# Sliding-window attention on one core: score products cut into 32x64 tiles, values of four batches in one burst

**Trace summary.** The page is one execution under the profiler, slowest core; times in us unless marked ns, Lnnn a source line. Parts: engine busy times, 40 slices in busy tenths (PEclk is TensorE's granted clock), DMA queues, the critical chain, the costliest instruction groups (busy, mean ns, idle before and its releaser), DMA issues.

```text
span 117.8 us, 3188 instructions
## 1 busy us (share of the span) xinstructions
PE 106.8 (91%) x926; PEld 79.4 (67%) x926; DVE 91.9 (78%) x270; ACT 83.1 (71%) x295; POOL 68.3 (58%) x70
## 2 busy tenths in 40 slices
PE   6999999999999956668798999999999999999970
PEld 2453676789988824657676786887777878877550
DVE  5597999897789997598678798688997766865741
ACT  4008748567886998575898697896878987979510
POOL 8557677767763077777777777677777710000000
PEclk9999999999999999999999999999999999999999
DMA  3998669744587221321222122121313320000102
GB/s 81 419 361 232 248 179 222 229 130 125 147 245 228 77 77 26 93 64 46 77 55 68 38 68 72 33 68 44 100 38 81 89 60 0 24 29 0 45 0 89
DMA packets 11696, 12.69 MB, mean 108 GB/s; under 512 B 5777, under 2 KB 9530, under 8 KB 11552
## 3 DMA queue, kind: packets, MB, share of 16 engines
q1 hardware_dynamic: 8176, 5.58, 16.8%
q0 software_dynamic: 3072, 4.87, 15.1%
q10 hardware_dynamic: 432, 2.05, 4.4%
HBM read 13.65 MB, written 2.52 MB: 137 GB/s over the span
## 4 chain that ended last, share of the span: by engine, by line
PE 51%; DMA 13%; ACT 11%; issue 11%; DVE 10%; POOL 2%; SPq 0%; POOLq 0%; ACTq 0%; DVEq 0%
PE bank L1052 10%; PE bank L975 5%; PE bank L1108 5%; PE bank L1033 5%; PE bank L1050 4%; PE bank L1091 4%; DMA cst<-const 3%; PE bank L960 3%; PE bank L1076 3%; DMA w_rows<-early 3%; DMA hist<-new_rows,patch_idx 3%; PE bank L1068 3%; ACT early L518 3%; DMA early<-w_rows 2%; PE bank L1029 2%
## 5 line engine op out<-in xcount | busy, mean ns | idle before, releaser
L413 POOL DMA_INDIRECT hist<-new_rows,patch_idx x32 | 33.3, 1041 | 9.8 <-issue 9.2
L518 ACT ACTIVATE early<-bank,negmax 128x160 f32<-128x160 f32 x64 | 24.6, 390 | 10.8 <-DVE negmax L788 9.5
L399 POOL DMA_INDIRECT hist<-cache,hist_idx x22 | 21.6, 981 | 7.7 <-issue 6.4
L1052 PE MATMUL bank<-early,qbd 128*128 128x160 f32 x128 | 22.6, 299 | 0.0
L788 DVE TENSOR_REDUCE negmax<-bank 128x2 f32<-128x320 f32 x32 | 15.7, 489 | 8.1 <-PE bank L1052 6.9
L1052 PEld LDWEIGHTS bank<-early,qbd 128*128 128x128 f32 x128 | 19.4, 192 | 0.6
L508 ACT COPY early<-bank 128x384 f32<-128x384 f32 (+2 forms) x36 | 15.8, 442 | 0.8 <-issue 0.5
L518 ACT ACTIVATION_READ_ACCUMULATOR early<-bank,negmax 128x1 f32 x64 | 12.6, 197 | 0.0
L405 POOL DMA_INDIRECT qkv<-new_rows,patch_idx x8 | 8.4, 1050 | 7.0 <-DMA new_rows<-qkv 4.8
L1033 PE MATMUL bank<-cst,early 128*128 128x128 f32 x64 | 12.3, 274 | 0.0
L1029 PE MATMUL bank<-cst,hist 128*128 128x128 f32 x32 | 8.9, 279 | 2.9 <-DMA hist<-new_rows,patch_idx 2.8
(11 more groups left out here) (156 smaller groups left out, 218.4 us busy)
## 6 DMA issues: line engine op xcount, KB each, us to landing
hist<-cache SPq DMA_DIRECT2D x80, 16.0 KB
early<-xT ACTq DMA_DIRECT2D x1, 1024.0 KB, 7.0
out<-junk SPq DMA_DIRECT2D x8, 128.0 KB
new_rows<-qkv SPq DMA_DIRECT2D x3, 256.0 KB, 2.6
low_sb<-low SPq DMA_DIRECT2D x2, 320.0 KB, 4.4
Wqkv_sb<-WqkvT ACTq DMA_DIRECT2D x1, 512.0 KB, 4.9
hist<-new_rows,patch_idx POOLq DMA_INDIRECT x32, 2.5
cst<-const ACTq DMA_DIRECT2D x1, 468.0 KB, 3.9
```

The lines of the kernel that those rows point to most:

```text
L399: nc.gpsimd.indirect_dma_start(hist[:, b, :], None, cache, bass.IndirectOffsetOnAxis(ap=hist_idx[:, b:b + 1].bitcast(U32), axis=0)).then_i ...
L413: nc.gpsimd.indirect_dma_start(hist[:, b, :], None, new_rows[0:rows], bass.IndirectOffsetOnAxis(ap=patch_idx[:, b:b + 1].bitcast(U32), axi ...
L518: nc.scalar.activation(Pr[:, n % 8, h, :], S_ps[n % 2][:, h, :], ACT.Exp, bias=negmax[:, n % 4, h:h + 1], accum_out=esum[:, g % 2, HH * j ...
L1052: last = nc.tensor.matmul(S_ps[n % 2][:, h, :], qbd[:, g % 2, BT * h + j, :, :].rearrange("p g t -> p (g t)"), ring[:, n % 8, HH * WINDOW: ...
```

**Old kernel.**

| | before |
|---|---|
| time, median of 3 (range) | 120.14 us (119.83 to 121.18) |
| profiled execution: its own time / span | 119.78 / 117.8 us |
| TensorE matmul busy | 106.8 us (91%), 926 matmuls |
| VectorE busy | 91.9 us (78%) |
| ScalarE busy | 83.1 us (71%) |
| GpSimd busy | 68.3 us (58%) |
| chain that ended last | TensorE 51%, DMA 13%, ScalarE 11%, issue 11%, VectorE 10% |

**Task.**

```python
x = x + L0(x); x = x + L1(x); x = x + L2(x)          # projections and token mixing
q, k, v = rms/rope(x @ Wq.T), rms/rope(x @ Wk.T), x @ Wv.T     # 8 query heads, 4 key heads, head width 32
# new keys and values are written into the cache blocks; then, per batch, over the window of 128:
scores = einsum('bghtd,bgsd->bghts', q, k_all) * SCALE
p = softmax(where(allowed, scores, -inf))
o = einsum('bghts,bgsd->bghtd', p, v_all)
x = x + o @ Wo.T
```

**Modification.** Queries are no longer spread into a block-diagonal tile: one VectorE copy moves the four batches' transposed queries into `queries`. Each score product becomes four products of 32 rows x 64 columns of weights, one per key head, in two row halves of two PSUM banks; the mask becomes two products of 160 columns. The new keys' transpose and copy join the step (TensorE, ScalarE). Values of a tile's four batches are issued in one burst, directly behind a batch's scores. Value sums, query transposes and output rows share bank 7, with waits on one another. The normalising sums use two 64-column products. The transposes of `x3` go two tiles at a time and all their copies to VectorE. Ahead of the loop, the keys' rotation and store come in four parts, not five; ScalarE does the diagonals of the mixing tables before the mask preparations; TensorE does the block look-ups after `z`.

```diff
-K_PARTS = (slice(0, 2), slice(2, 4), slice(4, 6), slice(6, 7), slice(7, 8))
+K_PARTS = (slice(0, 2), slice(2, 4), slice(4, 6), slice(6, 8))
...
-        S_ps = [bank[i][:, 0:HH * KEYS].rearrange("p (h k) -> p h k", h=HH) for i in (0, 1)]
...
+        S_ps = [two.rearrange("p (q k) -> p q k", q=2)[:, :, 0:KEYS] for two in (two_banks[0][:, :], two_banks[1][:, :])]
+        step_ps = [bank[4], bank[5]]
...
+        O_ps = bank[7][:, 0:BT * HH * T].rearrange("p (b n) -> p b n", b=BT)
+        qT_ps = bank[7][:, 0:HH * P].rearrange("p (h k) -> p h k", h=HH)
+        res_ps = bank[7][:, HH * P:HH * P + D]
...
             # ScalarE, step_out
+                if m % BT == 2 and m + 2 < B:
+                    first = (m + 2) % 8
+                    nc.scalar.copy(ring[:, first:first + BT, STEP_W:],
+                                   step_ps[m % 2][:, STEP_W:STEP_W + P].rearrange("p (b t) -> p b t", b=BT))
...
             # ScalarE
-            def qbd_out(g):
...
-                for j in range(G // 2, G):
-                    rows = slice(HD * j, HD * j + HD)
-                    last = nc.scalar.copy(qbd[rows, g % 2, :, j, :],
-                                          bank[2][rows, 0:HH * P].rearrange("p (n t) -> p n t", t=T))
...
             # VectorE (its own qbd_out and new_keys_out go)
+            def queries_out(g):
...
+                nc.vector.tensor_copy(queries[:, g % 2, :, :, :].rearrange("p j h t -> p h j t"),
+                                      qT_ps.rearrange("p h (j t) -> p h j t", j=BT)).then_inc(v_queries, 1)
...
             # TensorE, scores
-                nc.tensor.matmul(S_ps[n % 2], sel_sb[:, j, :], free(bad[:, g, :], (0, HH), (1, KEYS)), start=True, stop=False)
-                for h in range(HH):
-                    last = nc.tensor.matmul(S_ps[n % 2][:, h, :], qbd[:, g % 2, BT * h + j, :, :].rearrange("p g t -> p (g t)"),
-                                            ring[:, n % 8, HH * WINDOW:], start=False, stop=(h == HH - 1))
+                for q in range(2):
+                    nc.tensor.matmul(S_ps[n % 2][:, q, :], sel_sb[:, j, :], bad[:, g, :], start=True, stop=False)
+                for k in range(G):
+                    rows = slice(HD * k, HD * k + HD)
+                    half = slice(HH * T * (k % 2), HH * T * (k % 2) + HH * T)
+                    last = nc.tensor.matmul(S_ps[n % 2][half, k // 2, :], queries[rows, g % 2, j, :, :].rearrange("p h t -> p (h t)"),
+                                            ring[rows, n % 8, HH * WINDOW:], start=False, stop=True)
...
             # TensorE, values (before: one batch a call, new_values behind the fourth)
+            def values(g):
...
+                pe.wait_ge(a_step, BT * g + 8)
+                if g >= 1:
+                    pe.wait_ge(v_res, g)
+                pe.wait_ge(v_queries, min(g + 3, TILES))
+                for j in range(BT):
+                    n = BT * g + j
+                    for k in range(G):
+                        cols = slice(HH * T * k, HH * T * k + HH * T)
+                        nc.tensor.matmul(O_ps[HD * k:HD * k + HD, j, :], hist[:, n, KW + HD * k:KW + HD * k + HD],
+                                         ring[:, (n + 4) % 8, cols], start=(j == 0), stop=False)
...
             # TensorE, the loop
+            for n in range(B):
                 g, k = divmod(n, BT)
+                scores(n)
                 if n == 0:
                     step_in(-1)
+                if k == 0 and g >= 2:
+                    values(g - 2)
+                step_in(n)
+                if k == 2:
+                    if g >= 2:
+                        rows_out(g - 2)
+                    if g + 1 < TILES:
+                        queries_in(g + 1)
+                    if g >= 1:
+                        new_probs_in(g - 1)
...
+            step_in(B)
+            step_in(B + 1)
+            values(TILES - 2)
+            new_probs_in(TILES - 1)
             rows_out(TILES - 2)
+            values(TILES - 1)
             rows_out(TILES - 1)
```

More of the change, by code:

```diff
@@ L150, in sem @@
             return ctx.enter_context(nc.semaphore(name))
-        bank = [ctx.enter_context(nc.psum_tensor(f"bank{i}", [P, 512], F32)) for i in range(8)]
+        two_banks = [ctx.enter_context(nc.psum_tensor(f"banks{i}", [P, 1024], F32)) for i in range(4)]
+        bank = [two_banks[i // 2][:, 512 * (i % 2):512 * (i % 2) + 512] for i in range(8)]
         cst = sb("cst", [P, CONST_W])
@@ L306, in cond_resid_kernel @@
         C_ps = bank[2][:, 0:D]
-        z_ps = bank[3]
+        z_ps = bank[3][:, :]
         x1_ps = [[bank[i][:, 0:D] for i in two] for two in ((4, 5), (6, 7), (2, 3), (4, 5))]
@@ L310, in cond_resid_kernel @@
         x3T_ps = [bank[i][:, 0:D].rearrange("p (c n) -> p c n", c=C) for i in (3, 2)]
-        x3_ps = [bank[5][:, 0:D], bank[6][:, 0:D]]
+        x3_ps = [bank[i].rearrange("p (i c n) -> p i c n", i=2, c=C) for i in (6, 3, 6, 6)]
         kv_ps = [bank[i][:, 0:2 * KW] for i in (5, 6, 7)]
         q_ps = [bank[i][:, 0:QW] for i in (0, 1, 2)]
-        S_ps = [bank[i][:, 0:HH * KEYS].rearrange("p (h k) -> p h k", h=HH) for i in (0, 1)]
[L316 to L326, removed]
+        S_ps = [two.rearrange("p (q k) -> p q k", q=2)[:, :, 0:KEYS] for two in (two_banks[0][:, :], two_banks[1][:, :])]
+        step_ps = [bank[4], bank[5]]
+        PTn_ps = bank[6][:, 0:HH * P]
+        rsum_ps = bank[6][:, HH * P:2 * HH * P]
+        O_ps = bank[7][:, 0:BT * HH * T].rearrange("p (b n) -> p b n", b=BT)
+        qT_ps = bank[7][:, 0:HH * P].rearrange("p (h k) -> p h k", h=HH)
+        res_ps = bank[7][:, HH * P:HH * P + D]
         block = ctx.enter_context(nc.Block())
@@ L445, in _ @@
                 nc.scalar.activation(diagonal, diagonal, ACT.Identity, bias=1.0).then_inc(ready, 1)
+            act.wait_ge(v_shift, 1)
+            for i in range(TILES):
+                nc.scalar.activation(ends[:, i, :], cv("ends"), ACT.Identity, bias=shifted[:, i:i + 1]).then_inc(a_ahead, 1)
             act.wait_ge(p_C, 1)
@@ L451, in _ @@
             nc.scalar.activation(cossin[:, :, 1, :], ang[:], ACT.Sin).then_inc(a_sin, 1)
+            act.wait_ge(v_shift, 2)
+            for i in range(TILES):
+                nc.scalar.activation(bad[:, i, BLOCK:WINDOW], cv("ring")[:, BLOCK:], ACT.Relu, scale=-1.0,
+                                     bias=still_bad[:, i:i + 1]).then_inc(a_bad, 1)
             for k in range(PAIRS):
@@ L476, in _ @@
                     j = i - 1
+                    if j >= 2 and j % 2 == 0:
+                        k_root(j // 2 - 1)
                     act.wait_ge(p_kv, i)
@@ L538, in new_probs_out @@
                 if g >= 2:
[L539 to L540 removed]
+                    act.wait_ge(p_o, g - 1)
                 elif g == 0:
@@ L545, in new_probs_out @@
                     rows = slice(T * j, T * j + T)
-                    last = nc.scalar.copy(PTbd[rows, g % 2, :, j, :, :], PTn_by_head(rows))
+                    last = nc.scalar.copy(PTbd[rows, g % 2, :, j, :], PTn_ps[rows].rearrange("p (g n) -> p g n", g=G))
                 last.then_inc(a_ptn, 1)
             q_root(1)
-            qbd_out(0)
             q_root(2)
-            for i in range(X3_ON_ACT):
-                act.wait_ge(p_x3, i + 1)
-                nc.scalar.copy(x1[:, i, :], x3_ps[i % 2]).then_inc(a_x3, 1)
             step_out(-2)
@@ L558, in _ @@
             step_out(-1)
-            for n in range(B + 7):
+            for n in range(B + 3):
                 g, k = divmod(n, BT)
@@ L760, in _, with x3_out @@
             q_sums(2)
-            def qbd_out(g):
+            def x3_out(two):
+                dve.wait_ge(p_x3, two + 1)
+                nc.vector.tensor_copy(x1[:, 2 * two:2 * two + 2, :].rearrange("p i n -> p (i n)"),
+                                      x3_ps[two].rearrange("p i c n -> p (i c n)")).then_inc(v_x3, 1)
+            def queries_out(g):
                 dve.wait_ge(p_qT, g + 1)
@@ L810, in new_probs_out @@
                 if g >= 2:
-                    dve.wait_ge(p_o, BT * (g - 1))
+                    dve.wait_ge(p_o, g - 1)
                 elif g == 0:
@@ L816, in new_probs_out @@
                     rows = slice(T * j, T * j + T)
-                    last = nc.vector.tensor_copy(PTbd[rows, g % 2, :, j, :, :], PTn_by_head(rows))
+                    last = nc.vector.tensor_copy(PTbd[rows, g % 2, :, j, :], PTn_ps[rows].rearrange("p (g n) -> p g n", g=G))
                 last.then_inc(v_ptn, 1)
             def o_out(g):
-                dve.wait_ge(p_o, BT * (g + 1))
+                dve.wait_ge(p_o, g + 1)
                 dve.wait_ge(v_rsum, g + 1)
@@ L836, in res_out @@
                 elif g == 0:
[L837 to L846, removed]
+                    dve.wait_ge(v_x3, PAIRS)
+                nc.vector.tensor_tensor(res[:, g % 2, :], res_ps, x1[:, g, :], ALU.add).then_inc(v_res, 1)
+            queries_out(0)
             q_sums(3)
[L848 to L851, removed]
+            x3_out(0)
```

(114 more changed lines are left out.)

107 lines of the change are left out of this document (26 added, 81 removed).

**Outcome.** Run time went up by 4.5%.

| | before | after |
|---|---|---|
| time, median | 120.51 us | 126.08 us (125.57 to 127.7) |
| ratio to before, 95% interval | | 1.045 [1.036, 1.054] |
| span of the profiled execution | 117.8 us | 123.8 us |
| TensorE matmul busy | 106.8 us (91%) | 107.3 us (87%) |
| VectorE busy | 91.9 us (78%) | 87.9 us (71%) |

The account below looks back on a forecast made before the run. TensorE was taken to bound the loop, with ScalarE and the gathers close below; 0.9 us less a round over five and a half rounds gives 5 us, the tail perhaps half a microsecond: 114.8 us, between 112.3 and 118.0.

Parts of the forecast that it names:

- TensorE as the pace: In the attention loop TensorE sets the pace, busy 47.20 of 48 us, against ScalarE 40.28 and VectorE 38.05.
- The gain in TensorE's work: In the loop, cheaper scores, values and sums cut TensorE's round of four batches from 7.9 to about 6.5 us.
- The scores: A batch's four score products, as eight shorter 32x64 tile products, take 0.35 instead of 0.54 us: about 0.8 us a round.
- The values: Values of four batches in one burst take 0.6 instead of 1.0 us a round, a gain of 0.4.
- The sums: The normalising sums on TensorE give a little more gain each round; no separate size given.
- a round of 7.0 us: A loop round of four batches takes 7.0 us, 0.9 less, with ScalarE about 7.0 with waits and GpSimd's gathers about 6.6.
- The work of ScalarE: In a loop round ScalarE loses two query copies, gets one key copy: 6.2 us busy, about 7.0 with waits for maxima.
- The tail: At the kernel's end, with three users of one bank in series, perhaps half a microsecond is given.
- The start: Before batch 9 the gathers set the pace; no gain or loss was sized there.
- The way to the other side: Row tiles don't overlap, shape changes drain the array, scores stay 0.54 us, bank waits: about 121.5 us; over 1% slower 0.07.

**Why the prediction was wrong.**

**The main cause.** The change put TensorE's work into a new order, in which the queue stops for VectorE and then leaves VectorE and ScalarE without scores. In each round of four batches TensorE stood 1.15 to 1.21 us ahead of the burst of values, until VectorE had added the last output rows out of the bank that the burst writes; and 2 us of other products (output rows, queries, new probabilities and their sums) stood in one lump between two scores. The round grew from 7.94 to 8.59 us, though its products took less time. TensorE's new order put alone into the kernel before, with whole-array scores and with values and output rows in separate banks, made that kernel 4.8% slower [4.1%, 5.5%], as much as the whole change (4.5%); there too a part of the loss was a stop for VectorE of up to 0.94 us a round, at a bank that output rows share with the new keys. The changed kernel with the burst one batch later, the output rows taken out of the lump and VectorE's addition moved along with them took 120.78 us, 1.004 [1.001, 1.007] of before, instead of 126.08. The low clock at the start of the loop isn't the cause: at a mean clock of 1.00 over the whole program, one execution of the changed kernel with its idle pieces there filled took 125.77 us, and three of the kernel before with the new order took 124.91 to 126.06 us.

**TensorE as the pace: right before the change, wrong after it.** The prediction read a loop in which TensorE was busy 47.2 of 48 us and took that for the rule of the new loop. After, it was busy 42 of 48 us.

**The gain in TensorE's work: right in kind, more than twice too large.** The prediction had 7.9 us a round fall to about 6.5. Without its stop the new round holds 8.52 - 1.15 = 7.4 us of work. The scores were to give 0.2 us a batch and gave nothing. Here are a batch's mask, its scores, the transpose of keys behind them and that of probabilities, first before the change, then after it (start, length, engine, line, operation):

```profile
75.40 0.31 PE L1050 MATMUL bank<-bad,sel_ints 128*128 128x320 bf16 x1
75.55 0.71 PE L1052 MATMUL bank<-early,qbd 128*128 128x160 f32 x4
76.09 0.27 PE L1029 MATMUL bank<-cst,hist 128*128 128x128 f32 x1
76.20 0.38 PE L1033 MATMUL bank<-cst,early 128*128 128x128 f32 x2
...
81.58 0.30 PE L1013 MATMUL banks<-bad,sel_ints 128*128 128x160 bf16 x2
81.81 0.50 PE L1017 MATMUL banks<-early,queries 32*64 32x160 f32 x8
82.24 0.33 PE L991 MATMUL banks<-cst,hist 128*128 128x128 f32 x1
82.41 0.38 PE L995 MATMUL banks<-cst,early 128*128 128x128 f32 x2
```

From start to start, four 32x64 products with their two passes took 0.43 us, not 0.35, against 0.54 for the two whole products with their two passes (which the prediction counted as four). But the mask ahead of them took 0.23 us against 0.15, and the first transpose behind them 0.17 against 0.11: together 0.83 us a batch against 0.80. The sum had no term for mask and transpose. Whole-array scores in the changed kernel with the later burst confirm it: the mask's two products then took 0.14 us, so it is the tiles behind them and not their number that costs, and from mask to mask it took 1.06 us against 1.05 with tiles. (The round was 0.2 us longer with them, 0.15 of it where the burst, itself in tiles, stands directly behind the scores.) The Trainium skill (TensorEngine Tiling (Array Packing), Key Properties) says that changing the tiling mode drains the engine; the trace agrees, with those 0.23 us against 0.15 and 0.17 against 0.11 on the two sides of the tiles. The values were sized well: 0.44 us for the burst and 0.57 for the new tokens' part, against four times 0.25 and 0.43 before, a gain of 0.4 us. The sums were said to give a little; new probabilities and sums together rose from 0.65 to 0.90 us.

**The step that failed: a round of 7.0 us, put together from the busy times of the engines.** The prediction added up each engine's work, took the largest with some waiting, and never followed one round through the new order of the queues. The work of ScalarE was even right: forecast at 6.2 us a round, it was busy 34.73 of 48 us, which is 6.2 us of a round of 8.59. What set the round was a circle through two engines, each of which takes its instructions in the order of the code. The burst waits for VectorE's addition; on VectorE that stands behind the copies of the new probabilities and the maxima of the round's last batch; those maxima wait for that batch's scores, which stand on TensorE behind the lump; and the lump stands behind the burst. One turn takes 8.6 us (bursts at 80.18 and 88.76 us), longer than any one engine's work. That the addition held the burst is shown: done before those copies it let the burst start at once, and the time fell to 122.69 us. That the lump costs as well is shown too: with the burst moved away from its stop, but the lump left, the kernel still took 124.25 us with a round of 8.24 us, and TensorE then waited for ScalarE ahead of the masks; with the output rows and their addition also moved it took 120.78 us with a round of 7.60. The Trainium skill (PSUM — Partial Sum Buffer, PSUM bank collisions raise a hardware error) has it that a product's write and another engine's read must be kept apart where they touch the same bank in the same partitions, whichever columns they use; so these waits belong to the sharing of a bank, and no run here left one out to see.

**The tail: said to give half a microsecond, it cost 1.4.** From the last batch's scores to the end it took 12.76 us against 11.34. In the trace TensorE has idle pieces of 1.18, 0.56, 0.47 and 0.54 us there (L995 transposes the last batch's probabilities, L1050 is the burst, L1055 the new tokens' values, L1064 the output rows):

```profile
113.56 0.44 PE L995 MATMUL banks<-cst,early 128*128 128x128 f32 x2 [1.18 <-ACT early L505]
...
117.68 0.65 PE L1050 MATMUL banks<-early,hist 128*32 128x64 f32 x32 [0.56 <-issue]
118.80 0.64 PE L1055 MATMUL banks<-PTbd,qkv 128*32 128x256 f32 x8 [0.47 <-DVE PTbd L786]
119.98 1.13 PE L1064 MATMUL banks<-Wo_sb,spare 128*128 128x256 f32 x4 [0.54 <-DVE spare L796]
```

By the code only the second piece is a wait for the shared bank: the last burst waits there until VectorE has added the output rows ahead of it; the third waits for copies that stand behind that addition. The first, the longest, waits for ScalarE, which has the last batch's exponentials to do, and TensorE's order has no other work between. The kernel before with the new order alone has a tail of 11.29 us, so the order of the loop isn't the cause; how much of the 1.4 us is the bank's was not tried and stays open.

**The start: not in the sum at all.** The 10th batch's scores came 1.2 us later although the gathers began 0.4 to 0.7 us earlier. Part of it goes with the low clock from 46 to 56 us: with the idle stretches ahead of it filled, the mean clock there rose from 0.50 to 0.83 and those scores came 0.76 us sooner. Whole-array scores did the same without any filling: with the burst one batch later they raised that clock from 0.53 to 0.83, and the 10th batch's scores came 0.89 us sooner than with tiles. But the kernel before with the new order had them at 64.37 us at the full clock, so the order can delay the start as well, and how the 1.2 us divide stays open.

**The way to the other side.** The prediction named tiles that don't overlap, a drain at every change of tile shape and waits at the shared bank, at 121.5 us. The tiles did overlap. The changes of shape cost 0.14 us a batch, more than the 0.11 that the scores won, and the waits came. The price was still too low: the sum counted the bank as a surcharge and not as a link in a circle through two queues.

**What to carry to other kernels.**

When a change reorders the queue of the engine that sets the pace, walk one round through all queues, with each wait, before adding up busy times: work saved on one engine is worth nothing if its first product now waits for the last item in another engine's queue. Large pieces that feed nobody are best spread between the products that the other engines live on, above all with only two buffers between them. Two users of one accumulator bank are a wait in both queues; place the second user where the first one's reader has long been done. And price a change of tile shape on both sides of the tiled products, not only the products themselves: here a short group of tiles between whole-array work gave back all that it won.

**What the runs showed of the hardware that was not expected.**

TensorE's clock fell to the lower level, 1.2 of 2.4 GHz, from 46 to 56 us, after a stretch with idle pieces of 0.57 to 0.75 us, while the kernel before kept the full clock in its profiled execution through a stretch with pieces of 0.46 to 0.99 us (its other executions had mean clocks of 0.972 to 1.00, those of the changed kernel 0.959 to 0.972). Transposes of no use in these gaps raised the stretch's mean clock from 0.50 to 0.83, and so did whole-array scores in place of tiles, from 0.53 to 0.83. Eight products of 32x64 tiles over 160 columns took 0.43 us in all, though by the rate of the new tokens' value tiles in the kernel before the estimate had been 0.35. A mask of 160 columns twice took 0.14 us with whole-array products behind it and 0.23 to 0.24 us with the tiles behind it; the first whole-array transpose took 0.17 us behind the tiles and 0.11 behind whole-array products.
